# Recommender with target attention on one core: tag table built in blocks 2 to 7, PSUM constants from the first step, table copy and id clamps reordered

**Profiler page.** How to read it: one execution, slowest core, us unless ns; L and a number is a source line. 1 busy time by engine, 2 the same in 40 slices (tenths; PEclk the granted TensorE clock), 3 DMA queues, 4 the chain that set the end, 5 groups by cost and what they waited for, 6 DMA issues and landing times.

```text
span 1147.0 us, 24486 instructions
## 1 busy us (share of the span) xinstructions
PE 1050.0 (92%) x7362; PEld 707.2 (62%) x7362; DVE 620.8 (54%) x1749; ACT 755.4 (66%) x1812; POOL 852.3 (74%) x883
## 2 busy tenths in 40 slices
PE   2455889999999999999999999999999999999798
PEld 1333556766676666766676667666766676667443
DVE  6544546465646565465646564746465646665211
ACT  2566777576767777577757775777576867786111
POOL 6777877777777777777777777777777777777771
PEclk9977899999999999999999999999999999999899
DMA  8868791111111111111111111111111111115631
GB/s 146 47 81 82 131 58 38 28 29 31 29 28 29 31 29 28 29 28 32 28 27 30 29 29 28 29 31 29 28 29 30 29 28 29 28 30 72 133 26 7
DMA packets 52459, 47.71 MB, mean 42 GB/s; under 512 B 19233, under 2 KB 36866, under 8 KB 52178
## 3 DMA queue, kind: packets, MB, share of 16 engines
q0 software_dynamic: 28240, 29.94, 20.4%
q1 hardware_dynamic: 21994, 15.81, 4.9%
q10 hardware_dynamic: 2072, 0.10, 0.1%
HBM read 45.37 MB, written 3.23 MB: 42 GB/s over the span
## 4 chain that ended last, share of the span: by engine, by line
PE 80%; POOL 6%; DMA 5%; issue 4%; ACT 3%; DVE 2%; SPq 0%; ACTq 0%; DVEq 0%; POOLq 0%
PE ps L558 30%; PE ps L521 16%; PE ps L533 14%; PE ps L543 5%; PE ps L567 4%; PE ps L509 4%; POOL emb L409 3%; PE ps L686 3%; POOL parts L409 3%; PE ps L581 2%; DMA embT<-in_L_rec_item_emb 2%; DMA Sc<-srow 1%; DMA emb<-in_L_rec_item_emb,istage 1%; ACT idT L795 1%; PE ps L737 1%
## 5 line engine op out<-in xcount | busy, mean ns | idle before, releaser
L409 POOL DMA_INDIRECT emb<-spare,istage x700 | 661.5, 945 | 213.3 <-issue 210.8
L558 PE MATMUL ps<-h,A2s 128*128 128x400 f32 x1024 | 412.5, 526 | 27.3 <-ACT h L831 26.1
L814 ACT ACTIVATE h<-ps,qbias 128x200 f32<-128x200 f32 x1024 | 353.7, 433 | 91.1 <-PE ps L521 88.5
L1068 DVE TENSOR_TENSOR oh_lo<-ps,idT 100x1024 bf16<-100x1024 bf16 x242 | 166.8, 689 | 207.5 <-PE ps L533 206.8
L558 PEld LDWEIGHTS ps<-h,A2s 128*128 128x128 f32 x1024 | 180.3, 196 | 127.1 <-ACT h L831 28.6
L533 PEld LDWEIGHTS ps<-oh_hi,oh_lo 100*128 100x128 bf16 x2048 | 180.8, 130 | 83.8 <-issue 70.0
L521 PE MATMUL ps<-embT,wq 64*128 64x200 f32 x2048 | 216.7, 348 | 14.0 <-issue 11.7
L533 PE MATMUL ps<-oh_hi,oh_lo 100*128 100x98 bf16 x2048 | 217.8, 286 | 5.6 <-ACT cnt L824 5.5
L831 ACT ACTIVATE h<-ps,vecT 128x400 f32<-128x400 f32 x256 | 153.4, 599 | 85.9 <-PE ps L558 85.6
L521 PEld LDWEIGHTS ps<-embT,wq 64*128 64x128 f32 x2048 | 174.0, 190 | 52.2 <-issue 31.5
L824 ACT ACTIVATE cnt<-ps 128x392 bf16<-128x392 f32 x256 | 129.3, 505 | 60.7 <-PE ps L533 52.7
(11 more groups left out here) (155 smaller groups left out, 549.6 us busy)
## 6 DMA issues: line engine op xcount, KB each, us to landing
emb<-spare,istage POOLq DMA_INDIRECT x700, 2.4
embT<-in_L_rec_item_emb SPq DMA_DIRECT2D x12, 448.0 KB, 5.6
spare<-in_L_rec_item_emb SPq DMA_DIRECT2D x8, 384.0 KB, 12.9
Sc<-srow SPq DMA_DIRECT2D x128, 3.1 KB
parts<-in_L_rec_D SPq DMA_DIRECT2D x1, 2048.0 KB, 12.2
emb<-in_L_rec_item_emb,istage POOLq DMA_INDIRECT x100, 6.4
parts<-in_L_rec_D POOLq DMA_DIRECT2D x1, 1280.0 KB
embT<-in_L_rec_item_emb SPq DMA_DIRECT2D x2, 384.0 KB
```

What stands on the lines that cost most here:

```text
L409: pool.indirect_dma_start(out=dst, out_offset=None, in_=table, in_offset=bass.IndirectOffsetOnAxis(ap=idx, axis=0)).then_inc(done, 16)
L558: i = mm(z2, A2s[:, c, :], h1[:, j % 2, c, :], start=(c == 0), stop=(c == HK - 1))
L814: i = nc.scalar.activation(h1[:, j % 2, m, L * h:L * h + L], ps[:, BZ1 + 2 * (j % 2) + h, L * m:L * m + L], ACT.Relu, bias=bias)
L1068: i = v.tensor_tensor(oh[0:LH, j % 2, :, :].rearrange("l v (m d) -> l v m d", d=2), (kiota if const else iota)[0:LH, comp, 0:n].rearrange( ...
```

**Old kernel.**

| what | us |
|---|---|
| median of 3 timed runs | 1157.68 (1152.53 to 1165.87) |
| time of the profiled execution | 1148.84 |
| its span | 1147.0 |
| TensorE (PE) busy | 1050.0 (92%) |
| GpSimd (POOL) busy | 852.3 (74%) |
| ScalarE (ACT) busy | 755.4 (66%) |
| VectorE (DVE) busy | 620.8 (54%) |
| chain that ended last | PE 80%, POOL 6%, DMA 5%, issue 4%, ACT 3%, DVE 2% |

**Reference program.**

```python
target_video = item_emb[0][item_cat[:, 0]]
hist_emb = item_emb[0][hist_ids]                       # 512 x 200 x 64
q = jnp.broadcast_to(target_video[:, None, :], hist_emb.shape)
attn_in = jnp.concatenate([q, hist_emb, q - hist_emb, q * hist_emb], axis=-1)
score = _mlp3(attn_in, A1, a1, A2, a2, A3, a3)[..., 0]  # 256 -> 256 -> 128 -> 1
score = jnp.where(hist_mask <= 0, -1e9, score)
w = jax.nn.softmax(score, axis=-1) * maskf
w = w / jnp.maximum(w.sum(-1, keepdims=True), 1e-6)
hist_att = (w[..., None] * hist_emb).sum(1)
author_pool = _mean_pool(item_emb[1][hist_author_ids], maskf)
tag_pool = _mean_pool(item_emb[7][hist_tag_ids], maskf)
base = jnp.concatenate([user_g, item_g, ctx_g, u_num, i_num, c_num, hist_att, author_pool, tag_pool,
                        target_video * hist_att, target_video - hist_att], axis=-1)
# three cross layers and an MLP 512-256-256 on base, then a linear head: one number per row
```

**Modification.**

- The tag table's first six slices are taken out of block 0. Block 0 builds the seven author slices and the tag table's last slice; the other six tag slices are loaded into a slot of their own (tslot, in the tile cnt) and split one per block in blocks 2 to 7.
- The iota and the weight constant are put into PSUM bank 7 before the first step, and all one-hots and weights read them there. The set-up transposes use banks 4 and 6 instead; the tag ids are transposed in block 1, through bank 5.
- The prologue loads and clamps the target ids first, then the history ids of group 0 (a quarter); the other three quarters and the other categories are clamped later.
- The copy to `spare` is issued by ScalarE's queue in the prologue instead of SyncE's in block 0. GpSimd waits for it at chunk C0 = 12 of block 0 and reads `spare` from there on.
- TensorE's transposes of group 1 of block 0 move from before the first step into pass 0.

```diff
-        cnt_r = sb("cnt", [P, KT * B])
+        cnt_r = sb("cnt", [P, CNTW + 2 * SG * E])
...
         parts = [parts_r[:, t, :].rearrange("p (h e) -> p h e", e=3 * E) for t in range(2)]
         cnt = cnt_r[:, :].bitcast(BF16)[:, 0:NHI * P].rearrange("p (h v) -> p h v", v=P)
-        baseT = cnt_r[:, :].rearrange("p (k b) -> p k b", b=B)
+        baseT = cnt_r[:, 0:KT * B].rearrange("p (k b) -> p k b", b=B)
+        xw = cnt_r[:, KT * B:KT * B + KT * 32].rearrange("p (k c) -> p k c", c=32)
+        tslot = cnt_r[:, CNTW:CNTW + 2 * SG * E].rearrange("p (h e) -> p h e", e=E)
+        assert KT * B + KT * 32 <= CNTW + 2 * SG * E
...
-        SET = (BWB, BCN)
+        SET = (BZ2, BCN)
...
-        N_SET = 6
+        N_SET = 7
...
-        NS2 = 2 * NSL
+        NS2 = NSL + 1
+        NT = NSL - 1
+        C0 = 12
...
         @block.sync
         def _(sp):
+            sp.dma_start(cat_i[:, :, NU:NU + NI], item_cat.rearrange("(q p) f -> p q f", p=P)).then_inc(ld_item, 16)
             sp.dma_start(hid_i.rearrange("c (g p) -> c g p", p=P),
                          hist_ids.rearrange("b l -> (b l)").rearrange("(g c p) -> c g p", c=GR, p=P)
                          ).then_inc(ld_hid, 16)
-            for t, off in ((user_cat, 0), (item_cat, NU), (ctx_cat, NU + NI)):
-                sp.dma_start(cat_i[:, :, off:off + t.shape[1]],
-                             t.rearrange("(q p) f -> p q f", p=P)).then_inc(ld_cat, 16)
...
                                  ).then_inc(ld_mrow, 16)
             load_mask(0)
+            for t, off in ((user_cat, 0), (ctx_cat, NU + NI)):
+                sp.dma_start(cat_i[:, :, off:off + t.shape[1]],
+                             t.rearrange("(q p) f -> p q f", p=P)).then_inc(ld_cat, 16)
...
-            sp.wait_ge(ld_ids, 48)
+            sp.wait_ge(ld_ids, 32)
-            def copy_rows(n):
-                r = slice(CROWS * n, CROWS * (n + 1))
-                sp.dma_start(spare[r, :].rearrange("(p b) e -> p (b e)", p=P),
-                             item_emb[0, r, :].rearrange("(p b) e -> p (b e)", p=P)).then_inc(copied, 16)
...
                                      ).then_inc(ld_tab[n], 16)
-            SLICES = (9, 13, NS2)
-            load_slices(0, SLICES[0])
+            load_slices(0, 3)
+            sp.dma_start(ids_i[1].rearrange("p (q l) -> p q l", l=L),
+                         tag_ids.rearrange("(q p) l -> p q l", p=P)).then_inc(ld_tid, 16)
+            load_slices(NSL, NS2)
+            load_slices(3, NSL)
+            def load_tag(i):
+                sp.wait_ge(tab_sub, 2 * NS2 + 2 * i)
...
+                rows = item_emb[NI - 1, bass.ds(i * (2 * P * SG), 2 * P * SG), :]
+                sp.dma_start(tslot.rearrange("p (g b) e -> p g (b e)", b=2),
+                             rows.rearrange("(g p b) e -> p g (b e)", p=P, b=2)).then_inc(ld_tag, 16)
             def move_scores(b, first):
                 if not first:
...
-                        for r in range(NCOPY):
-                            copy_rows(r)
             move_scores(0, True)
-            with sp.Fori(1, NBLK) as b:
+            move_scores(1, False)
+            with sp.Fori(0, NT) as i:
+                load_tag(i)
+                move_scores(i + 2, False)
+            with sp.Fori(NT + 2, NBLK) as b:
                 move_scores(b, False)
...
                         pool.sem_inc(turns, 1)
+                    if first and c == C0:
+                        pool.wait_ge(copied, 16 * (NCOPY + 2))
                     for h in range(2):
-                        gather(emb[:, c, E * h:E * h + E], table, istage[:, u, h, c:c + 1], got[c])
-            gather_block(0, 0, True, item_emb[0])
-            gather_block(1, 1, False, item_emb[0])
-            pool.wait_ge(copied, 16 * (NCOPY + 2))
-            with pool.Fori(2, NBLK, 2) as b:
-                gather_block(b, 0, False, spare)
-                gather_block(b + 1, 1, False, spare)
+                        gather(emb[:, c, E * h:E * h + E], item_emb[0] if first and c < C0 else spare, istage[:, u, h, c:c + 1], got[c])
+            gather_block(0, 0, True)
+            with pool.Fori(1, NBLK - 1, 2) as b:
+                gather_block(b, 1, False)
+                gather_block(b + 1, 0, False)
+            gather_block(NBLK - 1, 1, False)
             pool.wait_ge(pl_ok, Q)
+            pool.wait_ge(cat_ok, 1)
             pool.dma_start(D1e, D1[0:P * KE, :].rearrange("(k p) n -> p k n", p=P)).then_inc(ld_d1e, 16)
...
                 n_set[0] += 1
-                return SET[n % 2] if n < N_SET + Q else BWB
+                return SET[n % 2]
             pe.wait_ge(consts, 5)
             pe.wait_ge(hid_ok, 1)
+            k = set_bank()
+            for h in range(2):
+                i = nc.tensor.transpose(ps[:, k, P * h:P * h + GR], hid_f[:, 4 * h * P:(4 * h + 1) * P], ident[0:GR, 0:GR])
+            i.then_inc(setT, 1)
+            pe.wait_ge(hid_ok, 2)
             for h in range(2):
                 k = set_bank()
-                for g in range(4):
+                for g in range(1, 4):
                     i = nc.tensor.transpose(ps[:, k, P * g:P * g + GR],
                                             hid_f[:, (4 * h + g) * P:(4 * h + g + 1) * P], ident[0:GR, 0:GR])
...
+                    if tags and p == Q - 1:
+                        pe.wait_ge(idE, 2 * Q - 1)
+                        transpose_ids(1, p)
                     if not last and p == PAIRS - 1:
                         transpose_group(b + 1, 0, attended=None if first else PB * b)
                     if last and p == PAIRS - 1:
...
+                    if tags and p < Q - 1:
+                        transpose_ids(1, p, TG * b + GROUP[p] + 1)
...
             transpose_group(0, 0, True)
-            transpose_group(0, 1)
             steps(0, 0, first=True)
-            pe.wait_ge(idE, 2 * Q)
+            steps(1, 1, tags=True)
             pe.wait_ge(tab_sub, 2 * NS2)
-            for t, k0, k1 in ((0, 0, Q), (1, Q, 2 * Q - 1)):
-                with pe.Fori(k0, k1) as k:
-                    steps(2 * k + 1, 1)
-                    steps(2 * k + 2, 0, k=k, t=t)
+            with pe.Fori(0, Q) as k:
+                steps(2 * k + 2, 0, k=k, t=0)
+                steps(2 * k + 3, 1)
+            pe.wait_ge(tab_sub, 4 * NSL)
+            with pe.Fori(Q, 2 * Q - 2) as k:
+                steps(2 * k + 2, 0, k=k, t=1)
+                steps(2 * k + 3, 1)
+            steps(NBLK - 2, 0, k=2 * Q - 2, t=1)
             steps(NBLK - 1, 1, last=True)
             layer2(NBLK, -1, False)
             pool_product(2 * Q - 1, 1, BK)
...
+            act.wait_ge(ld_ids, 32)
+            for n in range(NCOPY):
+                r = slice(CROWS * n, CROWS * (n + 1))
+                act.dma_start(spare[r, :].rearrange("(p b) e -> p (b e)", p=P),
+                              item_emb[0, r, :].rearrange("(p b) e -> p (b e)", p=P)).then_inc(copied, 16)
+            r = slice(CROWS * NCOPY, V)
+            act.dma_start(spare[r, :], item_emb[0, r, :]).then_inc(copied, 16)
+            act.dma_start(spare[V:V + P, :], item_emb[0, V - 1:V, :].to_broadcast([P, E])).then_inc(copied, 16)
...
+            def tag_first(i):
+                act.wait_ge(ld_tag, 16 * i + 16)
+                nc.scalar.activation(parts[1][:, bass.ds(i * (2 * SG), 2 * SG), 0:E], tslot, ACT.Copy).then_inc(tab_hi, 1)
+            def tag_second(i):
+                act.wait_ge(tab_sub, 2 * NS2 + 2 * i + 1)
+                nc.scalar.activation(parts[1][:, bass.ds(i * (2 * SG), 2 * SG), E:2 * E], tslot, ACT.Copy).then_inc(tab_hi, 1)
...
-            transposed(0, 1, 0, False)
             steps(0, 0, first=True)
-            with act.Fori(0, NBLK // 2 - 1) as k:
-                steps(2 * k + 1, 1)
+            steps(1, 1, tags=True)
+            with act.Fori(0, NT // 2) as k:
+                steps(2 * k + 2, 0, k=k, tag=2 * k)
+                steps(2 * k + 3, 1, tag=2 * k + 1)
+            with act.Fori(NT // 2, NBLK // 2 - 2) as k:
                 steps(2 * k + 2, 0, k=k)
+                steps(2 * k + 3, 1)
+            steps(NBLK - 2, 0, k=2 * Q - 2)
             steps(NBLK - 1, 1, last=True)
             counts_out(NBLK - 1, PB - 1, 1)
             relu2(NBLK, -1)
...
+            dve.wait_ge(ld_item, 16)
+            clamp(cat_x[:, NU, :], cat_i[:, :, NU], cat_w[:, :, NU], item_ok)
+            piece = lambda x, g0, g1: x.rearrange("c (h g p) -> c h g p", h=2, p=P)[:, :, g0:g1, :]
             dve.wait_ge(ld_hid, 16)
-            clamp(hid_f, hid_i, hid_w, hid_ok, float(1 << 24))
-            dve.wait_ge(ld_cat, 48)
-            clamp(cat_f[:, :, :], cat_i[:, :, :], cat_w[:, :, :])
-            for f in range(NCAT):
-                first = 0 if f < NU else NU if f < NU + NI else NU + NI
-                i = v.tensor_scalar(cat_x[:, f, :], cat_f[:, :, f], float((f - first) * V), None, ALU.add)
-            i.then_inc(cat_ok, 1)
```

(127 more changed lines are left out.)

90 lines of the change are left out of this document (33 added, 57 removed).

**Predicted.** GpSimd's gather list was taken as the bound: -4.5 us start, about -8 stretching, +3 (perhaps +10) copy wait, +1 late clamp, about -8 on 1148.8, so 1141; with the higher timed median of 1157.7, 1144 us, range 1134 to 1159.

**After the run.** Run time went down by 0.89%.

In the first comparison the changed kernel took 1148.5 us (median of 19 runs, 1144.4 to 1156.0) and the kernel before 1161.0 us (19 runs, 1152.5 to 1171.1): ratio 0.9911, 95% interval 0.9891 to 0.9932 (the two medians alone give 0.989). The profiled executions lie much closer: 1148.8 before, 1146.8 after, with spans of 1147.0 and 1145.0 us.

A forecast was written before the change was run, and what follows sets the result against it.

The forecast's parts named there:

- over 1% was held the likelier: Whole kernel's time: chances 0.60 faster, 0.32 within 1%, 0.08 slower.
- GpSimd's list of gathers paces the kernel, not TensorE: Whole run: 700 gathers 1.25 us apart set the pace; TensorE's two blocks take 121.9 us against 124.8 for 100 gathers.
- The gathers start 4.5 us earlier: Prologue: target gathers, clamped first, start near 6 us instead of 10.57: -4.5 us.
- PSUM constants take 8 us of stretching away, the tag slices' share only moves: First 100 gathers: 22 us of stretching beside about 62 us of VectorE SBUF work; 24 go to PSUM constants, about -8 us.
- The step that failed: First 100 gathers: 22 us of stretching set against VectorE's 62 us of SBUF work, 24 of it moved: about -8 us.
- The wait for the copy costs 3 us, perhaps 10: Block 0, chunk 12, near 42 us: gathers stop until the 3.2 MB copy lands, competing with four table slices.
- The 1 us put down for the late clamp of three quarters of the ids: Late clamp of three quarters of the history ids adds 1 us.
- The sum of -8 us: All terms together: about -8 us on the profiled 1148.8, so 1141.
- Block 0's shortening is mostly slack, and late TensorE in the timed runs may add some gain: Block 0, 14 table slices to 8: mostly slack; may remove TensorE lateness from the timed median of 1157.7, otherwise it stays.
- the prediction's 154.6: Block 1 on TensorE: said to begin near 154.6 us, making TensorE late until level with the gathers in the last block.

The follow-up runs named there:

- the second pair of profiles: Both kernels unchanged, profiled again and timed side by side on one chip: before 1149.8 us, changed 1148.1 us, ratio 0.9992.

**Why the prediction was right or wrong.**

The time, 1148.5 us, fell inside the range of 1134 to 1159, faster as forecast. By the ratio it was 0.9%, where over 1% was held the likelier; by the medians alone, 1.1%. The way to it was only partly the forecast one.

**GpSimd's list of gathers paces the kernel, not TensorE: right for the list, wrong in the "not".** The chain of waits gives TensorE 80%. But holding GpSimd so that the last gather ended 25.9 us later made the kernel before 25.7 us slower, and a hold that moved the changed kernel's last gather by 12.2 us brought it to 1158.7. TensorE paces the kernel before as well: 16 us of added matmuls in block 0 cost it 6.8 us. Moving the changed kernel's wait for the copy from chunk 12 to chunk 18 took 6.6 us off (1141.5).

**The gathers start 4.5 us earlier: right.** The history gathers start at 10.9 us instead of 15.9, the target gathers before them at 5.8 instead of 10.6. The target ids are clamped early enough that GpSimd goes from its set-up straight into the gathers.

**PSUM constants take 8 us of stretching away, the tag slices' share only moves: mis-sized in both halves.** A gather beside VectorE's work on SBUF is stretched, as the prediction says. The step that failed priced that work by its microseconds, all alike. What a gather loses is what is still to run of a VectorE operation on two SBUF inputs when the gather begins. The f32 splits of table slices (two subtractions of 1.085 us a slice, often back to back) lose it most: leaving six slices, twelve splits, out of the kernel before took 9.8 us of stretching from the first 100 gathers, with the SBUF constants untouched. Putting the SBUF constants back alone added 3.5 to 5.9 us, part of which may be that chip. A gather that began 0.04 us ahead of two one-hots from SBUF took its normal 0.94 us; one that began with 0.55 us of such a one-hot left took 1.37, and one that began with two splits running 2.78. In the first 100 gathers the change did save 8.7 us (22.1 to 13.4), but the splits moved to blocks 2 to 7 stretch the gathers there: the other 700 lose 6.1 us instead of 1.2. Net saving 3.8 us, not 8; in the second pair of profiles it is 0.7 us (22.2 to 14.7, and 8.0 instead of 1.2); there the changed kernel's gathers took 0.947 us at the median instead of 0.944, which alone is about 2 us. The Trainium skill says in "SBUF — State Buffer", section "Who interferes with whom", that a VectorE instruction with two SBUF inputs contends with a GpSimd instruction that reads SBUF. The trace agrees for the splits, the weights (1.57 us) and the one-hots (1.37 us), each where it was running when the gather began; with one input in PSUM the longest of the kernel before's 700 later gathers is 1.08 us.

**The wait for the copy costs 3 us, perhaps 10: mis-sized.** It is 7.5 us, 8.2 in the second profile. Copy, first table slices and ids share the first 50 us; ScalarE too waits 22.3 us for one slice, and TensorE's first layer of block 0 starts at 68.5 us instead of 44.6. The 1 us put down for the late clamp of three quarters of the ids did not come: GpSimd has no wait for VectorE there.

**The sum of -8 us: wrong.** By the profiles it is -5.0 (start) -3.8 (stretching) +7.5 (copy), -1.3 us at the last gather and -2.0 in the span. By the second pair it is -5.2 -0.7 +8.2, so +2.3 at the last gather, and -1.6 in the span, because there TensorE was late in the kernel before. Measured side by side on one chip, the kernels took 1149.8 and 1148.1 us, ratio 0.9992 with an interval of 0.9971 to 1.0012: no difference.

**Block 0's shortening is mostly slack, and late TensorE in the timed runs may add some gain: right as a reserve, but it was the larger part.** The main cause of the measured 12.5 us is, as far as the runs show, room for TensorE. The kernel before has none: its last transposes come 7.0 us behind the last gather, which is the distance at which TensorE is just level. In the changed kernel TensorE's first transposes for block 1 come at 134.2 us instead of 147.3 (the prediction's 154.6 is the second group of that block), and it is level from about block 13. With 16 us of matmuls added in block 0, the kernel before took 1156.2 us (6.8 more) and the changed kernel with the same addition 1146.9: 9.3 us apart, 0.8%, against 1.7 us without the addition on another chip. Two profiles of the kernel before differ by 3.4 us in span, with the last gather in the same place (1037.3 and 1037.6) and TensorE 4.9 us later.

**What stays open.** The kernel before took 1161 and 1162 us in two comparisons and 1149 to 1150 in two others, on other chips. None of its profiles is from an execution over 1153 us, so that TensorE is what comes late at 1161 was reproduced by added work, not seen. Gathers that are slower for every kernel don't explain it, since beside 1161.0 the changed kernel took 1148.5, as beside 1149.8 (1148.1). On the chip of 1162 us the kernel before was slower the lower its granted clock (1155 us at 0.972 and 0.973, 1167 to 1168 at 0.966 to 0.968), but holding GpSimd alone also gave 0.965 to 0.971, so the clock doesn't say which engine was late. There the changed kernel with SBUF constants took 1152.9 with TensorE level at the end (6.3 us behind), and its wait for the copy was 3.7 us longer than in the first profile; slower transfers there could make the kernel before later too, by its table slices. That wasn't separated.

**What to carry to other kernels.**

When an engine's gaps are called "issue" and are all alike (0.30 us behind nearly each of 800 gathers), the engine is full although its busy share says 74%; add up its list before believing a chain that names another engine. When two engines arrive level at the end, an advantage on one is worth nothing in a profile and something on a chip where the other comes late: compare on more than one chip and note who is how far behind. Work that is moved from a crowded stretch to a quiet one keeps part of its price if it disturbs the pacing engine in both: twelve splits cost 9.8 us in the first 100 gathers and some 5 to 7 us where they were moved to. And one pair of records that shows no disturbance acquits nothing: look at which of the two began first.

**What the runs showed of the hardware.**

- An indirect DMA of 128 rows on GpSimd that begins while VectorE works on two SBUF inputs is longer by nearly what is left of that work: 2.78 us instead of 0.94 with 1.96 us of two f32 subtractions (128x896) left, 1.57 with 0.76 us of two f32 weight operations (128x256) left, 1.37 with 0.55 us of a bf16 one-hot (100x1024) left. Where the one-hot began 0.04 us after the gather, the gather took 0.94. With the first input in PSUM there was no such stop: the longest of 700 gathers was 1.08 us.
- Four chained gathers of 128 rows took 25.8 us right behind gathers from the table itself, in which three of four lookups read one row, and 15.9 us behind gathers from the copy with 128 copies of that row; the first of them was waited for 13.2 and 3.4 us. What else was in flight differed too, so the cause isn't shown.
- The same program took 1149 to 1150 us on two chips and 1162 on a third. The changed one took 1148.1 beside 1149.8 and 1148.5 beside 1161.0.
